# Rounding the quantised own tiles on GpSimd instead of VectorE

## The chip, the cores and the metric

The kernel runs on the 8 cores of one Trainium2 chip. Every core runs the same program on its own data, and no core waits for another. The metric is the device time of the slowest core, in microseconds (us). Names: PE is TensorE, DVE is VectorE, ACT is ScalarE, POOL is GpSimd, SP is the engine whose queue issues most loads. SBUF is the on-chip memory, 128 partitions wide; PSUM takes what PE writes.

## The reference

A transformer layer on `x` of shape (4, 2048, 2048), fp32. Cut to what matters:

```
xn   = layernorm(x)
s    = attention(layernorm(xn), Wq, Wkv, Wout)   # 16 heads, one shared key and value head
g    = silu(FFN(xn))                             # 8-bit activations, ternary weights
x    = x + s * g

act_quant(x):  scale = 128 / max(|x|, over a token);  xq = clip(round(x * scale), -128, 127) / scale
```

The FFN quantises each token of `xn` to integers of 8 bits before it multiplies with the ternary gate and up weights. Rounding to an integer is done by adding and subtracting 12582912.0 (MAGIC) in fp32; the integers are exact in bf16.

## The kernel before

Each core owns 1024 tokens (half of one batch entry) in 8 tiles of 128 tokens, and also reads the other 8 tiles of its batch entry, since keys and values need all 2048 tokens. The program has stage 0 (tiles, queries, attention, output projection, and sums over the FFN weights), stage 1 (gate and up products) and stage 2 (down product). The change lies in the first part of stage 0, the loop over the own tiles 0 to 7 (some 125 us of the whole).

Every engine has its own program, in written order, and they meet at semaphores. What one own tile `i` needs:

- SP loads tile `i` into one of three buffers of `xt` (1 MB), and behind each such load two 1 MB slabs of FFN weights into the ring `wraw` of four, which ACT sums with `slab_sum_in_place`. `ldx(i + 3)` waits for `i_q >= i + 1`, that is until tile `i` has been rounded, and whatever stands behind it in SP's queue waits with it.
- VectorE: `moments` (L849, L854) of tile `i + 1`; copies `khT` (L903) and `aivB` (L907) of earlier tiles; `x_evict(i)` (L890), which takes the transposed tile out of PSUM into `xaT`; `rscales(i + 1)`; `quantize(i)`; `kv_evict(i)` (copies of keys and values, L898 and L899). The order is that of the loop at L937. For tile 7 the moments of tile 9 stand between `quantize` and `kv_evict`.
- `quantize(i)`: maximum (L870), four instructions on one column, scaling of the whole tile in place (L875), rounding to bf16 into one of two buffers `qb` (L878), and the diagonal `dg` (L882), 128x128 fp32, which waits until PE has used the one before (`i_bc`).
- ACT: `deviation(i + 1)`, `normalize(i + 1)` (two passes over the tile, L1229 and L1233), one slab sum, `iaT_evict(i - 1)` (L1239), `k_square(i)`, another slab sum.
- PE: transposes of the normalised tile (`x_transp`, L577), of the keys (`k_transp`, L585), the key and value products (`kv`, L562), then `xq_transp(i - 1)`: transposes of `qb` (L604) and the broadcast of `dg` (`qp<-dg,ones`, at L562) that sets `i_bc`. PE's transposes of tile `i + 1` wait for `iaT_evict(i - 1)`, since both use the PSUM tiles `tp`.
- GpSimd computes nothing. Its queue issues `wkv`, then `wq0` (4 MB read, converted to 2 MB on the way) when four tiles are normalised (`xab_rdy >= 4`), then `wq1` when ten are, and so on.

Of the kernel before, what the change touches and what calls it, by code (L numbers as in the profile page):

```python
# [13 lines left out]
ALU = mybir.AluOpType  # L14
# [5 lines left out]
DC, H, TT, TA, AC = 16, 16, 8, 16, 64  # L20
# [16 lines left out]
MAGIC = 12582912.0  # L37
# [15 lines left out]
def build_program():  # L53
    nc = bass.Bass("TRN2", target_bir_lowering=False)

    def din(name, shape, dt=F32):
        return nc.dram_tensor(name, list(shape), dt, kind="ExternalInput").ap()
# [5 lines left out]
    WqG = din("WqG", [4, 128, DC, 512])  # L63
# [18 lines left out]
    with es:  # L82
        def sbt(nm, shp, dt, st=es):
            return st.enter_context(nc.sbuf_tensor(nm, shp, dt))
# [7 lines left out]
        def sem(nm):  # L92
            return es.enter_context(nc.semaphore(nm))

        def sems(nm, n):
            return [sem(f"{nm}{i}") for i in range(n)]
# [17 lines left out]
        sclv = sbt("sclv", [128, 1], F32)  # L114
# [33 lines left out]
        wq0 = sbt("wq0", [128, DC, 512], BF16, pw)  # L148
# [8 lines left out]
        qb = sbt("qb", [128, 2, D], BF16, pa)  # L157
# [90 lines left out]
        ld_x, ld_ring, ld_wq, ld_wo = sems("ld_x", 5), sems("ld_ring", 4), sems("ld_wq", 2), sems("ld_wo", 4)  # L248
        ones_rdy, m_act, m_dve, m_sum, m_bc, m_thr = (sem("ones_rdy"), sem("m_act"), sem("m_dve"), sem("m_sum"),
                                                      sem("m_bc"), sem("m_thr"))  # L250
        var_rdy, std_rdy, nb_rdy, xab_rdy, xn_rdy = (sem("var_rdy"), sem("std_rdy"), sem("nb_rdy"),
                                                     sem("xab_rdy"), sem("xn_rdy"))
        xtr, xtr_ev, kv_mm, k_ev, v_ev, k_sq, k_tr, k_trev = (sem("xtr"), sem("xtr_ev"), sem("kv_mm"), sem("k_ev"),
                                                              sem("v_ev"), sem("k_sq"), sem("k_tr"), sem("k_trev"))
        k_std, k_sc = sem("k_std"), sem("k_sc")
        i_q, i_tr, i_trev, i_dg, i_bc, i_ai = (sem("i_q"), sem("i_tr"), sem("i_trev"), sem("i_dg"), sem("i_bc"),
                                               sem("i_ai"))
        q_mm, q_sq, q_ss, q_std, q_n, q_tr, q_trev = (sem("q_mm"), sem("q_sq"), sem("q_ss"), sem("q_std"),
# [21 lines left out]
        def end_stage(eng):  # L280
            eng.drain().then_inc(stage_end, 1)

        def begin_stage(eng, k):
            eng.wait_ge(stage_end, 5 * k)
# [60 lines left out]
        def x_buf(i):  # L345
            return i % 3 if i < TT else 3 + i - TT if i < TT + 2 else (i - 2) % 3

        def x_tile(i):
            return xe[:, x_buf(i) - 3, :] if x_buf(i) >= 3 else xt[:, x_buf(i), :]
# [160 lines left out]
        def gpsimd_prog(gpsimd):  # L510
            gpsimd.wait_ge(ld_x[0], 16)
            gpsimd.dma_start(out=wkv[:], in_=WkvG).then_inc(ld_wkv, 16)
            gpsimd.wait_ge(xab_rdy, 4)
            gpsimd.dma_start(out=wq0[:], in_=WqG[0]).then_inc(ld_wq[0], 16)
            gpsimd.wait_ge(xab_rdy, TT + 2)
            gpsimd.dma_start(out=wq1[:], in_=WqG[1]).then_inc(ld_wq[1], 16)
            gpsimd.wait_ge(q_mm, 8)
            gpsimd.dma_start(out=wq0[:], in_=WqG[2]).then_inc(ld_wq[0], 16)
            gpsimd.wait_ge(q_mm, 16)
            gpsimd.dma_start(out=wq1[:], in_=WqG[3]).then_inc(ld_wq[1], 16)  # L520
            gpsimd.wait_ge(q_mm, 32)
            gpsimd.wait_ge(q_trev, 32)
            gpsimd.dma_start(out=goB[:], in_=g_outB).then_inc(ld_go, 16)
            for g in range(4):
                gpsimd.wait_ge(s_exp, TA * (3 * g + 2))
                gpsimd.dma_start(out=wout[:, g * 4:(g + 1) * 4, :], in_=WoutG[g]).then_inc(ld_wo[g], 16)
            end_stage(gpsimd)

            begin_stage(gpsimd, 1)
            end_stage(gpsimd)  # L530

            begin_stage(gpsimd, 2)

            def ldsx(n):
                c = slice((n % 4) * 512, (n % 4 + 1) * 512)
                gpsimd.dma_start(out=sx[:, n % 2, 0, :], in_=s_scr[n // 4][:, c]).then_inc(ld_sx[n % 2], 16)
                gpsimd.dma_start(out=sx[:, n % 2, 1, :], in_=x_own[n // 4][:, c]).then_inc(ld_sx[n % 2], 16)

            gpsimd.wait_ge(ld_z1[2], 16)
            for i in range(NLATE):  # L540
                if i >= 3:
                    gpsimd.wait_ge(wl_q, i - 2)
                gpsimd.dma_start(out=wdr[:, i % 3, :], in_=WdT[8 * GLATE + i]).then_inc(ld_wl[i % 3], 16)
            gpsimd.wait_ge(wl_q, NLATE)
            gpsimd.dma_start(out=wd8e[:], in_=wd_scr[:, AC - QG:AC, :]).then_inc(ld_wd8[NG - 1], 16)
            for b in range(2):
                gpsimd.wait_ge(st_s[b], 16 * (TT // 2))
            ldsx(0)
            ldsx(1)
            for n in range(4 * NW):  # L550
                c = slice((n % 4) * 512, (n % 4 + 1) * 512)
                gpsimd.wait_ge(o_rdy, n + 1)
                gpsimd.dma_start(out=OUT[n // 4][:, c], in_=sx[:, n % 2, 1, :]).then_inc(st_o[n % 2], 16)
                if n + 2 < 4 * NW:
                    gpsimd.wait_ge(st_o[n % 2], 16 * (n // 2 + 1))
                    ldsx(n + 2)
            for b in range(2):
                gpsimd.wait_ge(st_o[b], 16 * 2 * NW)
# [270 lines left out]
        def vector_prog(vector):  # L829
            vq = Seq(vsem)  # L830

            def after(n):
                vector.wait_ge(vsem, n)
# [30 lines left out]
                                     ).then_inc(nb_rdy, 1)  # L864

            def quantize(i):
                b = i % 2
                xs = x_tile(i)
                vector.wait_ge(xn_rdy, i + 1)
                after(vq.at(vector.tensor_reduce(amaxv[:], xs, AX.X, ALU.max, apply_absolute_value=True)))  # L870
                after(vq.at(vector.tensor_scalar_max(amaxv[:], amaxv[:], EPS)))
                n = vq.at(vector.tensor_scalar_mul(ainv_all[:, i:i + 1], amaxv[:], 1.0 / 128.0))
                after(vq.at(vector.reciprocal(sclv[:], amaxv[:])))
                after(vq.at(vector.tensor_scalar_mul(sclv[:], sclv[:], 128.0)))
                after(vq.at(vector.tensor_scalar(xs, xs, sclv[:, 0:1], 127.0, ALU.mult, ALU.min)))  # L875
                if i >= 2:
                    vector.wait_ge(i_tr, 2 * (i - 1))
                vector.tensor_scalar(qb[:, b, :], xs, MAGIC, -MAGIC, ALU.add, ALU.add).then_inc(i_q, 1)  # L878
                after(n)
                if i:  # L880
                    vector.wait_ge(i_bc, i)
                vector.tensor_scalar_mul(dg[:], sid32[:], ainv_all[:, i:i + 1]).then_inc(i_dg, 1)  # L882
# [54 lines left out]
            for i in range(TT):  # L937
                moments(i + 1)
                if i:
                    k_evict(i - 1)  # L940
                if i >= 2:
                    a_evict(i - 2)
                x_evict(i)
                rscales(i + 1)
                quantize(i)
                if i == TT - 1:
                    moments(TT + 1)
                kv_evict(i)
# [123 lines left out]
            for oc in range(AC):  # L1072
                b = oc % 2
# [414 lines left out]
        block.vector(vector_prog)  # L1488
        block.scalar(scalar_prog)
        block.gpsimd(gpsimd_prog)  # L1490
        block.sync(sync_prog)
    return nc
# [53 lines left out]
```

## Time and profile before

| | us |
|---|---|
| median of 3 runs | 2282.22 |
| lowest and highest of them | 2261.89, 2544.25 |
| profiled execution | 2265.77 |
| its span, slowest core (core 0) | 2264.2 |
| spans of all cores | 2243.6 to 2264.2 |
| PE, DVE, ACT, POOL busy | 2040.7, 1482.3, 1365.7, 62.3 |

The span runs from the first to the last instruction of a core. The page cuts it into 40 slices of 56.6 us; the loop of the own tiles is the first two and a little more. In those slices PE is 3 and 5 tenths busy, DVE 6 and 8, ACT 5 and 7, and the DMA engines 8 and 9 tenths, with 250 and 296 GB/s. GpSimd's busy time is that of issuing loads.

### The profile page before, as it was taken

To read this page: it belongs to the slowest core of one execution; us is meant where nothing else is said; L and a number is where in the kernel's file an instruction comes from. 1 tells how busy PE (TensorE), PEld (TensorE's weight loads), DVE (VectorE), ACT (ScalarE), POOL (GpSimd) and SP (SyncE) were. 2 spreads that over 40 slices of the span, in tenths; PEclk is the share of its full clock that TensorE was granted. 3 is DMA by queue.
4 is the path that set the end of the run, shared out by engine and by line. 5 is a ranking of instruction groups with operands and counts; after the bars stand their busy time and mean duration, and the time that the engine had idled before them with its cause. 6 is when DMAs were issued, how large, how long until landed. Compare 5 with 4: busy or idle time off the path is not lost.

```text
span 2264.2 us, 32465 instructions; the slowest of 8 cores (2243.6 to 2264.2 us)
## 1 busy us (share of the span) xinstructions
PE 2040.7 (90%) x11204; PEld 1004.1 (44%) x11204; DVE 1482.3 (65%) x1442; ACT 1365.7 (60%) x1349; POOL 62.3 (3%) x119
## 2 busy tenths in 40 slices
PE   3578989999997999999999999999956798999997
PEld 2444446666443444444444444444422344444443
DVE  6885657667335666666669988888847566665651
ACT  5775589999664777677766666666634323333320
POOL 0000000000000000000000000000000011100111
PEclk8689999999998999999999999999987999999998
DMA  8997879998785999899977889998949444434322
GB/s 250 296 275 228 237 245 274 279 283 286 257 294 195 308 320 323 306 323 319 322 250 251 279 265 307 310 309 297 310 130 310 131 131 131 125 112 108 112 59 72
DMA packets 147839, 544.39 MB, mean 240 GB/s; under 512 B 11232, under 2 KB 76896, under 8 KB 95328
## 3 DMA queue, kind: packets, MB, share of 16 engines
q1 hardware_dynamic: 137264, 487.80, 65.8%
q0 software_dynamic: 10416, 54.53, 10.2%
q8 instruction: 93, 1.52, 0.3%
q14 instruction: 66, 0.54, 0.1%
HBM read 501.39 MB, written 58.72 MB: 247 GB/s over the span
## 4 chain that ended last, share of the span: by engine, by line
PE 66%; DMA 11%; DVE 8%; ACT 7%; issue 6%; SPq 0%; DVEq 0%; ACTq 0%; POOL 0%; POOLq 0%
PE pd L562 18%; PE pu L562 14%; PE pg L562 13%; PE pwo L562 5%; PE psS L562 4%; DMA wdraw<-WdT 4%; PE pav L562 4%; ACT attnU L1323 4%; PE qp L562 3%; DMA wraw<-WuT 3%; PE pzw L562 2%; PE pz L562 2%; DMA z1r<-z_scr 2%; DVE wd8s L1067 1%; DMA xt<-x_own 1%
## 5 line engine op out<-in xcount | busy, mean ns | idle before, releaser
L562 PE MATMUL pg<-iaT,wt 128*128 128x512 bf16 x2048 | 455.0, 380 | 15.7 <-DVE wt L1041 15.7
L562 PE MATMUL pu<-iaT,wt 128*128 128x512 bf16 x2048 | 454.6, 380 | 0.0
L1041 DVE SCALAR_TENSOR_TENSOR wt<-wraw,thrB,wsg 128x2048 fp8e4<-128x2048 f32 x128 | 295.6, 2347 | 38.2 <-ACT wsg L1354 37.9
L562 PEld LDWEIGHTS pg<-iaT,wt 128*128 128x128 fp8e4 x2048 | 200.8, 98 | 259.1 <-issue 19.1
L562 PEld LDWEIGHTS pu<-iaT,wt 128*128 128x128 fp8e4 x2048 | 200.9, 98 | 243.7 <-issue 3.9
L1323 ACT ACTIVATE attnU<-psS,ksc 128x1024 bf16<-128x1024 f32 x256 | 263.1, 1111 | 9.1 <-PE psS L562 7.1
L1354 ACT ACTIVATE wsg<-wraw,thrB 128x2048 bf16<-128x2048 f32 x128 | 249.8, 1993 | 16.9 <-DMA wraw<-WuT 8.8
L562 PE MATMUL pd<-wd,y2T 128*128 128x512 fp8e4 x1024 | 227.9, 380 | 0.0
L1361 ACT CAST yhi<-yv 128x1024 bf16<-128x1024 f32 x64 | 66.9, 1045 | 221.0 <-DVE yv L1097 221.0
L562 PE MATMUL pd<-wd8k,y2T 128*128 128x512 fp8e4 x768 | 178.0, 388 | 14.5 <-ACT sil L1408 11.0
L1429 ACT COPY z<-pzw 128x512 f32<-128x512 f32 x128 | 69.3, 588 | 186.2 <-PE pzw L562 186.0
L932 DVE TENSOR_REDUCE wabs<-wraw 128x1 f32<-128x2048 f32 x72 | 161.9, 2277 | 14.6 <-DMA wraw<-WuT 8.9
L562 PE MATMUL psS<-qhT,khT 128*128 128x512 bf16 x512 | 153.8, 382 | 18.0 <-ACT attnU L1323 14.5
L1112 DVE TENSOR_REDUCE zmg<-z 128x128 f32<-128x1024 f32 x56 | 106.2, 1897 | 78.9 <-ACT z L1429 77.5
L562 PEld LDWEIGHTS pav<-vT,attnU 128*128 128x128 bf16 x2048 | 133.7, 98 | 50.3 <-issue 2.0
L562 PE MATMUL pav<-vT,attnU 128*128 128x129 bf16 x2048 | 152.9, 220 | 0.5 <-ACT attnU L1323 0.4
L562 PEld LDWEIGHTS pd<-wd,y2T 128*128 128x128 bf16 x1024 | 100.5, 98 | 118.8 <-issue 1.3
L1420 ACT ACTIVATE y2T<-z,nmag 128x1024 bf16<-128x1024 f32 x64 | 73.5, 1148 | 128.2 <-DVE z L1134 123.5
L1055 DVE TENSOR_TENSOR z1st<-pz,z1st 128x1024 bf16<-128x1024 f32 x64 | 78.4, 1224 | 108.5 <-ACT z1st L1367 107.8
L562 PEld LDWEIGHTS pd<-wd8k,y2T 128*128 128x128 bf16 x768 | 76.3, 100 | 110.1 <-issue 23.6
L562 PE MATMUL qp<-wq,xaT 128*128 128x512 bf16 x512 | 123.0, 396 | 0.1
L1389 ACT ACTIVATE wdsg<-wdraw,thrB 128x2048 bf16<-128x2048 f32 x50 | 99.1, 1994 | 38.4 <-DMA wdraw<-WdT 38.4
(155 smaller groups left out, 2288.9 us busy)
## 6 DMA issues: line engine op xcount, KB each, us to landing
wraw<-WgT SPq DMA_DIRECT2D x126, 1024.0 KB, 10.4
wraw<-WuT SPq DMA_DIRECT2D x126, 1024.0 KB, 11.3
wdraw<-WdT SPq DMA_DIRECT2D x101, 1024.0 KB, 9.9
z_scr<-z1st SPq DMA_DIRECT2D x64, 512.0 KB, 5.5
z1r<-z_scr SPq DMA_DIRECT2D x64, 512.0 KB, 5.5
xt<-x_own SPq DMA_DIRECT2D x8, 1024.0 KB, 10.7
wq<-WqG POOLq DMA_DIRECT2D x4, 2048.0 KB, 20.1
wout<-WoutG POOLq DMA_DIRECT2D x4, 2048.0 KB, 19.9
```

Of the source, the lines that this page charges most:

```text
L562: return tensor.matmul(out, w, x, start=start, stop=stop, skip_group_check=skip)
L932: vector.tensor_reduce(slab_out(k), wraw[:, k % 4, :], AX.X, ALU.add, apply_absolute_value=True).then_inc(m_dve, 1)
L1041: vector.scalar_tensor_tensor(wt[:, oc % 2, mi, :, :], wraw[:, sl, :], thrB[:, mi:mi + 1], wsg[:, mi, :], ALU.is_gt, ALU.min, saturate=Fal ...
L1055: vector.tensor_sub(z1st[:, oc % 2, :, 1, :], pzw3, z1st[:, oc % 2, :, 0, :]).then_inc(z_lo, 1)
L1067: vector.scalar_tensor_tensor(wd8s[:, s % 2, :] if s >= 0 else wd8k[:, ternary_slabs[j], :], wd_tile(k), thrB[:, 2:3], wdsg[:, j % 2, :], ...
L1112: after(vq.at(vector.tensor_reduce(zmg[:], rows, AX.X, ALU.max, apply_absolute_value=True)))
L1323: scalar.activation(attnU[:, n % 8, :], psS[n % 2][:, :], AF.Exp, scale=ksc[:, n % TA:n % TA + 1]).then_inc(s_exp, 1)
L1354: scalar.activation(wsg[:, mi, :], wraw[:, sl, :], AF.Sign, bias=thrB[:, mi:mi + 1]).then_inc(w_sgn, 1)
L1361: scalar.copy(yhi[:, oc % 2, :], yv[:]).then_inc(y_hi, 1)
L1389: scalar.activation(wdsg[:, j % 2, :], wd_tile(k), AF.Sign, bias=thrB[:, 2:3]).then_inc(wd_sgn, 1)
L1420: scalar.activation(y2T[:, m % NY, :, :], z2[:, g, :].rearrange("p (q t) -> p q t", q=QG), AF.Identity, bias=nmag[:, 0:1]).then_inc(t_ev, 1)
L1429: scalar.copy(z2[:, g, hb * 512:(hb + 1) * 512], pzw[hb][:, :]).then_inc(z2_ev, 1)
```

## The change

VectorE's `quantize` ends its work on the tile with the scaling, which now raises a new semaphore `x_sc`. GpSimd waits for it and rounds the tile into `qb`; from tile 2 on it also waits until PE has transposed what `qb` held (`i_tr`). The rounding raises `i_q` as before, so PE and SP wait for the same semaphore, from another engine. VectorE goes from the scaling to the diagonal. On GpSimd the load of `wq0` no longer waits for `xab_rdy`; it stands in the program between the roundings of tiles 2 and 3.

```
         def gpsimd_prog(gpsimd):
             gpsimd.wait_ge(ld_x[0], 16)
             gpsimd.dma_start(out=wkv[:], in_=WkvG).then_inc(ld_wkv, 16)
-            gpsimd.wait_ge(xab_rdy, 4)
-            gpsimd.dma_start(out=wq0[:], in_=WqG[0]).then_inc(ld_wq[0], 16)
+            for i in range(TT):
+                if i == 3:
+                    gpsimd.dma_start(out=wq0[:], in_=WqG[0]).then_inc(ld_wq[0], 16)
+                gpsimd.wait_ge(x_sc, i + 1)
+                if i >= 2:
+                    gpsimd.wait_ge(i_tr, 2 * (i - 1))
+                gpsimd.tensor_scalar(qb[:, i % 2, :], x_tile(i), MAGIC, -MAGIC, ALU.add, ALU.add).then_inc(i_q, 1)
             gpsimd.wait_ge(xab_rdy, TT + 2)
...
             def quantize(i):
...
-                after(vq.at(vector.tensor_scalar(xs, xs, sclv[:, 0:1], 127.0, ALU.mult, ALU.min)))
-                if i >= 2:
-                    vector.wait_ge(i_tr, 2 * (i - 1))
-                vector.tensor_scalar(qb[:, b, :], xs, MAGIC, -MAGIC, ALU.add, ALU.add).then_inc(i_q, 1)
+                vector.tensor_scalar(xs, xs, sclv[:, 0:1], 127.0, ALU.mult, ALU.min).then_inc(x_sc, 1)
                 after(n)
                 if i:
                     vector.wait_ge(i_bc, i)
```

VectorE's instructions before, from the scaling of a tile to the eviction of the next one:

```order
L875 TENSOR_SCALAR xt<-xt,sclv 128x2048
L878 TENSOR_SCALAR qb<-xt 128x2048
L882 TENSOR_SCALAR dg<-sid,ainv_all 128x128
L898 CAST kst<-kvp 128x128
L899 CAST vT<-kvp 128x128
L849 BN_STATS stats<-xt 128x6 x4
L854 BN_AGGR stats<-stats 128x2
L903 COPY khT<-ktp 128x128
```

The same place in the changed kernel:

```order
L880 TENSOR_SCALAR xt<-xt,sclv 128x2048
L884 TENSOR_SCALAR dg<-sid,ainv_all 128x128
L900 CAST kst<-kvp 128x128
L901 CAST vT<-kvp 128x128
L855 BN_STATS stats<-xt 128x6 x4
L860 BN_AGGR stats<-stats 128x2
L905 COPY khT<-ktp 128x128
```

The rounding is gone between scaling and diagonal; nothing else has changed its place. GpSimd's queue before, from the load of `wkv` on, with the semaphores that each instruction waits for:

```order
L512 DMA wkv<-WkvG 128x4096 [waits ld_x0]
L514 DMA wq<-WqG 128x8192 [waits xab_rdy]
L516 DMA wq<-WqG 128x8192 [waits xab_rdy]
L518 DMA wq<-WqG 128x8192 [waits q_mm]
L520 DMA wq<-WqG 128x8192 [waits q_mm]
```

And in the changed kernel:

```order
L513 DMA wkv<-WkvG 128x4096 [waits ld_x0]
L520 TENSOR_SCALAR qb<-xt 128x2048 [waits x_sc] x2
L520 TENSOR_SCALAR qb<-xt 128x2048 [waits x_sc,i_tr]
L516 DMA wq<-WqG 128x8192
L520 TENSOR_SCALAR qb<-xt 128x2048 [waits x_sc,i_tr] x5
L522 DMA wq<-WqG 128x8192 [waits xab_rdy]
```

The first load of `wq` has three roundings ahead of it, and the second has all eight.

## Rows read from the trace of the kernel before

**Rows 1.** Chain that ended last, core 0: start us, us, what.
```profile
55.29 17.13 DMA xt<-x_own
...
86.07 1.92 PE tp L577 x16
...
88.55 0.87 DVE xaT L890
```
**Rows 2.** Timeline, tile 5 to 6: start us, us, engine, line, operation [idle before <-releaser].
```profile
91.45 2.09 ACT L1229 ACTIVATE xab<-xt,nbias,rstd 128x2048 bf16<-128x2048 f32 x1 [2.09 <-DVE nbias L863]
...
98.66 1.93 PE L577 MATMUL tp<-sid,xab 128*128 128x128 bf16 x16 [2.45 <-ACT iaT L1239]
...
100.80 0.23 DVE L903 COPY khT<-ktp 128x128 bf16<-128x128 bf16 x1 [0.20 <-PE ktp L585]
...
101.14 2.35 DVE L890 TENSOR_TENSOR xaT<-tp,gT 128x1024 bf16<-128x1024 bf16 x2
```
**Rows 3.** Waits of VectorE, 0 to 215 us: us in total, times, longest.
```profile
DVE khT L903 <- PE ktp L585: 1.6, 6, 0.4
```
**Rows 4.** Groups by line and form, VectorE, 0 to 200 us: busy us, mean ns.
```profile
L870 DVE TENSOR_REDUCE amaxv<-xt 128x1 f32<-128x2048 f32 x8 | 18.2, 2280 | 0.0
L875 DVE TENSOR_SCALAR xt<-xt,sclv 128x2048 f32<-128x2048 f32 x8 | 10.3, 1287 | 0.9
L878 DVE TENSOR_SCALAR qb<-xt 128x2048 bf16<-128x2048 f32 x8 | 9.8, 1226 | 1.3 <-DVE xt L875 0.9 <-PE tp L604 0.2
...
L882 DVE TENSOR_SCALAR dg<-sid,ainv_all 128x128 f32<-128x128 f32 x8 | 2.3, 282 | 0.1
```
**Rows 5.** Timeline: scaling, broadcast and diagonal of tiles 5, 6 and 7.
```profile
94.44 1.29 DVE L875 TENSOR_SCALAR xt<-xt,sclv 128x2048 f32<-128x2048 f32 x1
...
95.77 0.44 PE L562 MATMUL qp<-dg,ones 128*128 128x128 f32 x2
...
97.05 0.28 DVE L882 TENSOR_SCALAR dg<-sid,ainv_all 128x128 f32<-128x128 f32 x1
...
107.04 1.28 DVE L875 TENSOR_SCALAR xt<-xt,sclv 128x2048 f32<-128x2048 f32 x1
...
108.87 0.44 PE L562 MATMUL qp<-dg,ones 128*128 128x128 f32 x2
...
109.77 0.29 DVE L882 TENSOR_SCALAR dg<-sid,ainv_all 128x128 f32<-128x128 f32 x1
...
119.62 1.28 DVE L875 TENSOR_SCALAR xt<-xt,sclv 128x2048 f32<-128x2048 f32 x1
...
120.33 0.44 PE L562 MATMUL qp<-dg,ones 128*128 128x128 f32 x2
...
122.22 0.28 DVE L882 TENSOR_SCALAR dg<-sid,ainv_all 128x128 f32<-128x128 f32 x1
```
**Rows 6.** Timeline, 49 to 76 us: the loads of `wq0` and of tile 5.
```profile
49.53 2.09 ACT L1229 ACTIVATE xab<-xt,nbias,rstd 128x2048 bf16<-128x2048 f32 x1 [2.09 <-DVE nbias L863]
...
52.20 0.54 POOL L514 DMA_DIRECT2D wq<-WqG  x1 [43.41 <-ACT xab L1229]
...
52.53 1.29 DVE L875 TENSOR_SCALAR xt<-xt,sclv 128x2048 f32<-128x2048 f32 x1
...
55.29 0.33 SPq L401 DMA_DIRECT2D xt<-x_own  x1
...
72.51 2.47 DVE L849 BATCH_NORM_STATS2 stats<-xt 128x6 f32<-128x512 f32 x4 [3.80 <-DMA xt<-x_own]
...
75.60 1.91 ACT L1209 ACTIVATE wraw<-wraw 128x2048 f32<-128x2048 f32 x1 [5.22 <-DMA wraw<-WgT]
```
**Rows 7.** DMA queues, 56 to 58 us: packets, MB, share of 16 engines.
```profile
q0 software_dynamic: 17, 0.28, 80.0%
```
**Rows 8.** DMA queues, 60 to 68 us.
```profile
q1 hardware_dynamic: 64, 0.52, 17.6%
```
**Rows 9.** SP's loads of `xt` by source line, the load issued at 84.61 us.
```profile
DMA to landing us min/median/max: 6.6/6.6/6.6
```

More of the change, by code:

```diff
@@ L255, in build_program @@
         k_std, k_sc = sem("k_std"), sem("k_sc")
+        x_sc = sem("x_sc")
         i_q, i_tr, i_trev, i_dg, i_bc, i_ai = (sem("i_q"), sem("i_tr"), sem("i_trev"), sem("i_dg"), sem("i_bc"),
@@ L866, in quantize @@
             def quantize(i):
-                b = i % 2
                 xs = x_tile(i)
```

## The prediction

> **What bounds the kernel now.** I read the page first. The profiled execution took 2265.8 us (span 2264.2). PE is 90% busy over the whole, but only 3 and 5 tenths in the first two of 40 slices, and the edit lies wholly there: own tiles 0 to 7, up to about 125 us. The DMA engines are 8 and 9 tenths busy in the same slices. So the question is what sets the pace of the tile rounds there, and I read, in this order, the chain of work that ended last, the timeline of the rounds, what instructions of one kind take, and the DMA queues by stretch.
>
> The chain of work [rows 1] is to show one thing: which instructions of a round are on it. From tile 4 to tile 5 it goes through PE's transposes (86.07) to VectorE's `xaT` eviction (88.55), not through the rounding. Where the rounding of tile 2 has just ended, there stand 17.13 us of a load of `xt` (55.29).
>
> The timeline gives the period: `xaT` of tile 5 starts at 88.55 [rows 1] and of tile 6 at 101.14 [rows 2], so 12.6 us. VectorE looks full in it. But its `khT` copy at 100.80 had waited 0.20 us for PE's `ktp` transpose, which ends a second loop: ACT normalises tile 6 from 91.45 on (two passes of 2.09 us), sums a slab and copies `iaT` (some 4 us more), then PE transposes tile 6 (98.66 + 1.93) and the keys. VectorE waited so for `ktp` 6 times, 1.6 us in all [rows 3]. **Two loops of nearly one length bind the round, and the one through ACT and PE is the longer by 0.2 us.** Work taken from VectorE alone therefore shows only where that other loop is not met.
>
> **The change, part by part.**
>
> *Taken from VectorE:* 8 roundings of 1226 ns [rows 4]; with the gap between dependent instructions the diagonal comes 1.44 us after the end of the scaling (tile 6: 107.04 + 1.28 = 108.32, then 109.77 [rows 5]), and without a rounding at once: up to 1.3 us a tile, 10 us in all. What of it lies on the path:
> - Tiles 0 to 6: hidden, by the loop above. I count 0. With that cover gone it would be 7 x 1.3 = 9 us; nothing in the change shortens the loop through ACT and PE.
> - Tile 7: `kv_evict` comes behind the moments of tile 9 here, and those right behind the diagonal, so VectorE's own row of work sets when the next transposes get their keys. The scaling ends at 119.62 + 1.28 = 120.90, PE's broadcast of the tile before at 120.33 + 0.44 = 120.77, so the diagonal can start at 120.9 where it started at 122.22 [rows 5]. **-1.3 us.**
>
> *Added on GpSimd:* 8 roundings of 128x2048 fp32 to bf16. The trace has no GpSimd arithmetic, so I bound one from the same tile on other engines: not under VectorE's 1.23 us, which moves two elements a pass (slope below); VectorE's reduction of the tile, one element a pass, is 2.28 us [rows 4], ACT's pass 2.09 us [rows 2]; twice the reduction, 4.6 us, is my upper end. I take 2.3 us, the rate of one element a pass. The start of GpSimd behind another engine's semaphore: ACT's xab(3) began at 49.53 and takes 2.09 us, so it ended at 51.62, and GpSimd's load started at 52.20, 0.58 us later [rows 6]. So `qb` is ready 0.58 + 2.3 = 2.9 us after the scaling, against 1.4 us before: 1.5 us late (0.4 to 3.8).
> The Trainium skill, "GPSIMD Engine Reference", section 3.1, gives 1.03 cycles an element at 1.2 GHz for a body of at most two operations; an estimate from it is 1.76 us, with which the sum below would be about 1.6 us smaller. No run so far shows it.
>
> *Who waits for `qb`.* PE's transposes of it come a whole round later (behind the next tile's eviction and key-value products; a period is 12.6 us): hidden, even at 4.6 us. Not hidden is SP's queue: `ldx(i + 3)` waits for `i_q`, and behind it stand two slab loads.
>
> *Moved on GpSimd's own queue:* the load of `wq0`, 4 MB read. It started at 52.20, after xab(3); now it stands behind the rounding of tile 2, which can end at 52.53 + 1.29 (the end of its scaling) + 0.58 + 2.3 = 56.7. That is 4.5 us later, and the load of tile 5 goes from 55.29 to 56.8, 1.5 us later [rows 6]. Now the DMA: from 56 to 58 us there are packets of `wq0` alone (queue q0; none of q1, the tiles' and slabs' queue [rows 7]), and from 60 to 68 us q1 has only 17.6% of the engines [rows 8]. So tile 5, issued at 55.29, lands at 72.4, when `wq0` is done; VectorE waits 3.80 us for it, and ACT 5.22 us for the slab behind it [rows 6]. **This is the one wait of the stretch that DMA ends, and both edits push work into it.** In the new order q1 is empty from 56 us at the latest (I take 55.3, the end of tile 2's rounding before, which is an estimate) until tile 5's first packets. A load that meets a short queue takes 6.6 us [rows 9], of which 1 MB at the 300 GB/s and more of the page's busy slices is 3; of the rest I put 2 us ahead of the first packet: 56.8 + 2 = 58.8. The engines idle 58.8 - 55.3 = 3.5 us in which they worked before, and all that lands behind is late by this: tile 5 and the slab. Bounds: 1.5 us (only tile 5's issue counts) and 4.5 us (all of `wq0`'s delay). **+3.5 us.** This wait also takes up any lateness of rounds 2 and 3, since the landing does not hang on them. `wq0` itself is read first behind tile 8's transposes, over 40 us after it lands: hidden. `wq1` waits for xab(9), two tiles after the last rounding: unchanged.
>
> *The diagonal against the rounding.* VectorE's scaling takes 1287 ns for 2048 elements, the diagonal 282 ns for 128: 1005 ns for 1920, 0.52 ns an element. The reduction takes 2280 ns for 2048, 1.11 ns an element. So the diagonal too goes at double rate out of SBUF [rows 4], and it now runs beside GpSimd reading and writing SBUF. No row shows whether this holds either. Bounds: 0, or the diagonal stands until the rounding ends. It only matters where PE's broadcast comes after the rounding has started: tile 5 (broadcast 95.77 + 0.44 = 96.21; rounding could start at 95.73 + 0.58 = 96.31, a tie) and tile 6 (109.31 against 108.32 + 0.58 = 108.90) [rows 5]. Held, tile 6's diagonal starts at 108.32 + 2.88 = 111.20 instead of 109.77, and the moments queued behind it, with `khT` and the `xaT` eviction, come as late: 1.4 us. Tile 5: 98.61 instead of 97.05, less the 0.2 of slack, 1.4 us. I take both as held: **+2.8 us** (0 to 3 x 3.7 = 11 us, with a rounding of 4.6 us and tile 7 held too).
> The Trainium skill speaks against the change here: "SBUF — State Buffer", section "Who interferes with whom", says that VectorE in a mode that uses both of its port pairs and GpSimd lock each other out for a whole instruction, whichever starts first. By it the term is 2.8 us, without it 0; no run so far shows it.
>
> **Sum:** -1.3 + 3.5 + 2.8 = +5.0 us. 2265.8 + 5.0 = 2270.8, say 2271. The profiled execution lies between the lowest (2261.9) and the median (2282.2) of the runs shown; they differ among themselves by more than the sum.
>
> **Rivals.**
> - *No holding.* The engines do not disturb each other: -1.3 + 3.5 = +2.2 us, 2268. For it: no row shows a clash. Against: the double rate of both instructions.
> - *The tile passes the weights.* Tile 5 and its slab are through before `wq0`'s packets start (those come some time after the issue). Then the waits of 3.8 us at tile 5 go, and with tile 7: -3.8 - 1.3 = -5.1 us, 2261. Against: tile 5 is issued in the same moment as `wq0`, and a lead of at least 3 us, its own transfer, is needed; `wq0` issued at 52.20 had the engines to itself by 56 [rows 7].
> - *Slower: the rounding on GpSimd is long.* Above some length each round is scaling + 0.58 + X + the rest: the diagonal starts 0.58 + X after the scaling against 1.44, so a round costs X - 0.86 more. 8 rounds and the load's shift (1.2 + X) make 9X - 5.7; that passes 2% (45 us) at X = 5.6 us, 2.5 times the reduction. At 6 us: +48, 2314. Against: the instruction has one input and two additions.
> - *Nothing to see.* The lateness is smaller than reckoned and tile 7 pays for it: 2266.
>
> **Chances:** forecast 0.48, no holding 0.20, tile passes 0.12, nothing 0.16, long rounding 0.04. The range runs from 2258 (the passing tile, and a little of the runs' spread) to 2290 (held diagonals with 4.6 us: 5.8 + 11 - 1.3 = +15.5, or a run as high as the median shown). All but the long rounding stay within 2%, about what a measurement of this kernel can tell from no change: 0.95; slower 0.04; faster 0.01.
>
> **What would show it.** Right: a GpSimd rounding of about 2.3 us, SP's load of tile 5 near 56.8 and `wq0` near 56.7, VectorE's wait for tile 5 grown from 3.8 to about 7 us, the `khT` wait for PE in most rounds grown to about 1 us, a diagonal of tile 6 that starts or ends when GpSimd's rounding ends. Wrong: tile 5 landing before 70 us; a round of tiles 1 to 6 under 12.4 us, which would mean that the ACT–PE loop isn't the binding one; a rounding over 4.6 us.

## The result, and the profile after

The changed kernel is slower: 2281.74 us against 2264.98 us (medians of 18 runs each), ratio 1.0076 with a 95% interval of 1.006 to 1.0092, so +17 us. The ratio leaves out the runs in which the cores of a die ran longer at a lower clock.

The prediction's number, 2271, was 5 us above its own start of 2265.8; the loss is more than three times that. The profiled execution has a span of 2280.2 us, on core 1.

First what GpSimd and VectorE spend on the moved work. Groups by line and form of the changed kernel, core 1: busy us, mean ns | idle before.

```profile
L520 POOL TENSOR_SCALAR qb<-xt 128x2048 bf16<-128x2048 f32 x8 | 56.7, 7092 | 74.2 <-DVE xt L880 68.5 <-PE tp L610 5.7
...
L884 DVE TENSOR_SCALAR dg<-sid,ainv_all 128x128 f32<-128x128 f32 x8 | 20.9, 2612 | 2.9 <-PE qp L568 2.8
```

The rounding takes 7.09 us, where VectorE took 1.23 [rows 4] and the prediction took 2.3. The diagonal takes 2612 ns in the mean, where it took 282. The timeline of tile 2 shows both, and what stands behind them (start us, us, engine, line, operation):

```profile
46.37 2.34 DVE L892 TENSOR_TENSOR xaT<-tp,gT 128x1024 bf16<-128x1024 bf16 x2
...
52.26 1.29 DVE L880 TENSOR_SCALAR xt<-xt,sclv 128x2048 f32<-128x2048 f32 x1
...
53.76 7.08 POOL L520 TENSOR_SCALAR qb<-xt 128x2048 bf16<-128x2048 f32 x1 [5.57 <-DVE xt L880]
...
53.98 0.44 PE L568 MATMUL qp<-dg,ones 128*128 128x128 f32 x2
54.53 6.40 DVE L884 TENSOR_SCALAR dg<-sid,ainv_all 128x128 f32<-128x128 f32 x1 [0.98 <-PE qp L568]
...
58.26 2.67 DVE L900 CAST kst<-kvp 128x128 bf16<-128x128 f32 x1
...
58.66 2.46 DVE L855 BATCH_NORM_STATS2 stats<-xt 128x6 f32<-128x512 f32 x4
...
60.80 0.59 POOL L516 DMA_DIRECT2D wq<-WqG  x1
60.92 0.33 SPq L402 DMA_DIRECT2D xt<-x_own  x1
...
61.34 0.85 SPq L394 DMA_DIRECT2D wraw<-WgT  x2
...
61.91 2.35 DVE L892 TENSOR_TENSOR xaT<-tp,gT 128x1024 bf16<-128x1024 bf16 x2
...
69.33 7.08 POOL L520 TENSOR_SCALAR qb<-xt 128x2048 bf16<-128x2048 f32 x1 [7.94 <-DVE xt L880]
...
72.19 2.47 DVE L855 BATCH_NORM_STATS2 stats<-xt 128x6 f32<-128x512 f32 x4 [2.34 <-DMA xt<-x_own]
...
84.35 1.91 ACT L1211 ACTIVATE wraw<-wraw 128x2048 f32<-128x2048 f32 x1 [11.28 <-DMA wraw<-WgT]
...
86.96 0.17 DVE L868 RECIPROCAL rstd<-sqv 128x2 f32<-128x2 f32 x1 [8.90 <-ACT sqv L1223]
```

PE's broadcast ends at 54.42, the diagonal starts at 54.53, 0.8 us after GpSimd has started to round, and ends with that rounding at 60.9. The copy `kst` behind it ends with it too, at 60.93: it takes 2.67 us, where it took 0.28. The round from one `xaT` eviction to the next is 61.91 - 46.37 = 15.5 us, against 12.6 [rows 1, 2]. SP's load of tile 5 leaves at 60.92 and `wq0` at 60.80, where they left at 55.29 and 52.20 [rows 6]. Tile 5 still lands at 72.1, as before, ahead of `wq0` (22.0 us from issue to landing, so 82.8), and VectorE's wait for it is smaller, 2.34 us here and none on the seven other cores. What is late is the slab behind it: ACT waits 11.28 us for it where it waited 5.22 [rows 6], and VectorE 8.90 us for ACT. The chain that ended last (start us, us, what) goes here from the rounding to that slab:

```profile
53.76 7.09 POOL qb L520
61.34 22.87 DMA wraw<-WgT
```

The cores differ by up to 20 us in their spans, so I use a second measure below: when a core starts its first score product (`psS`), the end of the part that the change touches. The view by tile of `psS` shows it, on core 1 of the kernel before:

```profile
L562 PE MATMUL psS<-qhT,khT x194: 376/378/631, 293.8 to 399.4; 128*128 128x512 bf16 x194
```

and of the changed kernel:

```profile
L568 PE MATMUL psS<-qhT,khT x148: 376/378/631, 319.2 to 399.4; 128*128 128x512 bf16 x148
```

The mean of that start over the eight cores is 296.6 us before and 315.2 us after: +18.6 us. The loss is made ahead of the attention. Of it 11.6 us are there when VectorE evicts tile 7, and 3.5 us come in the round from there to the eviction of tile 8 (19.3 us on each core, against 15.9), where the diagonal of tile 7 is held on all eight cores. The last 3.5 us come later; no run takes them apart.

### The profile page after: what moved, and what is told of

Same layout as the page of the kernel before. It is cut to its first block, busy times and chain, and to the rows that moved or that the text cites. A ratio compares the mean times of both kernels' runs of the same rounds, so it can differ in the third digit from the quotient of the medians.

```text
span 2280.2 us, 32464 instructions; the slowest of 8 cores (2259.6 to 2280.2 us)
## 1 busy us (share of the span) xinstructions
PE 2043.5 (90%) x11204; PEld 1005.2 (44%) x11204; DVE 1484.4 (65%) x1434; ACT 1368.0 (60%) x1349; POOL 118.7 (5%) x127
## 3 DMA queue, kind: packets, MB, share of 16 engines
q0 software_dynamic: 10416, 54.53, 9.8%
## 4 chain that ended last, share of the span: by engine, by line
PE 65%; DMA 11%; DVE 9%; ACT 7%; issue 6%; POOL 1%; SPq 0%; DVEq 0%; ACTq 0%; POOLq 0%
PE pd L568 18%; PE pu L568 14%; PE pg L568 14%; PE pwo L568 5%; DMA wdraw<-WdT 4%; PE psS L568 4%; PE pav L568 4%; ACT attnU L1325 3%; DMA wraw<-WgT 3%; PE pzw L568 2%; PE qp L568 2%; DMA z1r<-z_scr 2%; PE pz L568 2%; DVE wd8s L1069 1%; DMA wraw<-WuT 1%
## 5 line engine op out<-in xcount | busy, mean ns | idle before, releaser
L1043 DVE SCALAR_TENSOR_TENSOR wt<-wraw,thrB,wsg 128x2048 fp8e4<-128x2048 f32 x128 | 295.6, 2348 | 34.7 <-ACT wsg L1356 34.6
```

What stands on the lines that cost most here:

```text
L1043: vector.scalar_tensor_tensor(wt[:, oc % 2, mi, :, :], wraw[:, sl, :], thrB[:, mi:mi + 1], wsg[:, mi, :], ALU.is_gt, ALU.min, saturate=Fal ...
```

## The experiments

Three suspects: **H**, the held diagonals; **L**, the loads that wait for the rounding; **W**, the place of `wq0`. Each run is the changed kernel with one or more of them undone, against the kernel before, 5 rounds. "Held" is the number of diagonals over 1 us in the profiled execution, a mean over cores; "start" is the mean start of the attention, and in brackets its distance from 296.6.

| run | H undone | L undone | W undone | ratio (95%) | held | start, us |
|---|---|---|---|---|---|---|
| changed kernel | | | | 1.0076 (1.0060 to 1.0092) | 4.0 | 315.2 (+18.6) |
| e1 | | | x | 1.0087 (1.0069 to 1.0106) | 4.9 | 316.7 (+20.1) |
| e2 | x | | | 1.0062 (1.0043 to 1.0081) | 0 | 316.7 (+20.1) |
| e10 | x | | x | 1.0052 (1.0033 to 1.0071) | 0 | 312.4 (+15.8) |
| e6 | | x | | 1.0121 (1.0050 to 1.0193) | 5.8 | 311.8 (+15.2) |
| e11 | | x | x | 1.0083 (1.0053 to 1.0113) | 5.2 | 311.3 (+14.7) |
| e9 | x | x | | 0.9970 (0.9941 to 1.0000) | 0 | 295.6 (-1.0) |
| e5 | x | x | x | 1.0037 (0.9974 to 1.0100) | 0 | 295.4 (-1.2) |

The runs e5 to e8 had wide intervals, so there the start of the attention carries the reading. Each start is a mean over the cores of one profiled execution and has no interval; I read no difference of two or three us between rows of this table.

**W alone (e1).**

```
-                if i == 3:
+                if i == 2:
+                    gpsimd.wait_ge(xab_rdy, 4)
                     gpsimd.dma_start(out=wq0[:], in_=WqG[0]).then_inc(ld_wq[0], 16)
```

> The changed kernel with one thing undone: the load of wq0 stands ahead of the rounding of tile 2 on GpSimd's queue and waits for the fourth normalised tile, as before the change. The changed kernel took 17 us more than the one before. Theory W (slabs 7 and 8 land late, since they now stand behind or beside wq0): the cost falls to some +8 us, ratio 1.0035. Theory L (SP's loads wait for a rounding of 7.1 us) and theory H (diagonals held beside the rounding): it stays at +14 to +17 us, ratio 1.006 to 1.0075, and ACT still waits over 5 us for a slab in the rounds of tiles 4 and 5.

Nothing came back. The place of `wq0` by itself is not the cost. What it changes is who waits: with `wq0` at 48 to 53 us, VectorE waits for tile 5 again, 4.1 to 6.0 us on five cores, and ACT's waits for slabs in those rounds are 4.7 us at most, where I had expected over 5.

**H alone (e2).** The even tiles get a diagonal of their own, `dge`.

```
-                if i:
-                    vector.wait_ge(i_bc, i)
-                vector.tensor_scalar_mul(dg[:], sid32[:], ainv_all[:, i:i + 1])
+                if i >= 2:
+                    vector.wait_ge(i_bc, i - 1)
+                vector.tensor_scalar_mul((dge, dg)[i % 2][:], sid32[:], ainv_all[:, i:i + 1])
```

> The changed kernel with two buffers for the diagonal in turn, so that VectorE never waits for PE's broadcast and writes the diagonal right behind the scaling, before GpSimd has started to round. Theory H (the held diagonal, 3 to 6 of 8 on a core, 6.4 us each, is the main cost): no diagonal over 0.3 us, and the cost falls from +17 to +5 us or less, ratio under 1.0025. Theory L (the loads): no held diagonal, but +12 us or more, ratio 1.005 or more, as the tiles and slabs go out as late as before.

No diagonal is held, and the attention starts as late as ever. Theory H, that they are the main cost, fell as I had put it. In place of the held diagonals stand waits for slabs. The waits of ACT, 0 to 215 us, core 6 of this run (us in total, times, longest):

```profile
ACT wraw L1214 <- DMA wraw<-WgT: 37.7, 8, 15.7
```

In the changed kernel, whose rounds the diagonals draw out, the same row of the same core is smaller:

```profile
ACT wraw L1211 <- DMA wraw<-WgT: 16.1, 4, 7.5
```

**L alone and all three, first try (e3, e4).** A fourth buffer `xf` for the own tiles, in memory that is free until tile 8; SP's load of tile `i + 3` waits for the scaling of tile `i`. In all runs with this buffer VectorE also waits, before it evicts tile 8, for the last rounding, since `xoT` takes the place of `xf`.

```
-            return i % 3 if i < TT else 3 + i - TT if i < TT + 2 else (i - 2) % 3
+            return (0, 1, 2, 5)[i % 4] if i < TT else 3 + i - TT if i < TT + 2 else (i - 2) % 3
...
                 held = max([j for j in range(i) if x_buf(j) == x_buf(i)], default=-1)
+                if 3 <= i < TT or TT + 2 <= i < TT + 5:
+                    sync.wait_ge(x_sc, i - 2 if i < TT else i - 4)
                 if 0 <= held < TT:
                     sync.wait_ge(i_q, held + 1)
```

> The changed kernel with a fourth buffer for the own tiles, and SP's load of the next tile goes out when VectorE has scaled the tile three before it, not when GpSimd has rounded it: loads leave at about the times they left before the change. Theory L: the cost falls from +17 to +6 us or less, ratio under 1.003, and ACT's waits for slabs fall to those of before (11 us in all up to 215 us). Theory H: it stays at +12 us or more, ratio 1.005 or more, with 3 to 6 diagonals of over 6 us on a core.

> All three together: wq0 early, two diagonals, four tile buffers; GpSimd still rounds for 7.1 us a tile. If the cost has no fourth part, this is no slower than the kernel before (ratio 0.999 to 1.001), and faster by the 1.3 us of tile 7 at most, since the loop through ACT and PE still binds the round at 12.4 to 12.6 us. A ratio over 1.003 would show a fourth part.

e3 gave 1.0086 (1.0060 to 1.0111), e4 1.0050 (1.0031 to 1.0069), starts of 318.5 and 309.4 us. Both are spoilt by a fault of mine, and it is a small picture of theory L. SP's queue in e4, core 1:

```profile
85.79 0.49 SPq L410 DMA_DIRECT2D xe<-x_oth  x1
116.00 0.33 SPq L410 DMA_DIRECT2D xt<-x_oth  x1
116.42 0.85 SPq L400 DMA_DIRECT2D wraw<-WgT  x2
```

With four buffers and the old rule for the later tiles, tile 10 took the buffer of tile 6 and waited for a rounding two tiles later than meant; the slabs behind it left at 116.42, where they leave at 95.60 on the same core of e5. e5 and e6 put it in the place of tile 4 (`(i - 1) % 3`).

> The run with all three parts had a fault of its own: with its buffers the load of tile 10 took the place of tile 6, waited for that rounding and left at 116.0 us instead of about 97, with the slabs behind it; up to there its rounds had the 12.6 us of the kernel before, with no held diagonal. Here tile 10 takes the place of tile 4. If the three parts (held diagonals, held loads, wq0) are the whole cost, this is level with the kernel before: ratio 0.998 to 1.001, first product of the attention at about the time before (294 to 301 us by core). If a fourth part remains it stays at 1.004 or more.

> Only the loads freed from the rounding (four tile buffers, tile 10 in the place of tile 4); wq0 and the single diagonal stay as in the changed kernel. Theory L (the late loads are most of it): ratio 1.003 or less. Theory H (the held diagonals are enough for most of the cost by themselves): 4 to 6 diagonals of 6.4 us a core, each a longer round, ratio 1.006 to 1.008.

e5: the attention starts 1.2 us earlier than in the kernel before, so no fourth part shows there. The ratio, 1.0037, lies above the expected 0.998 to 1.001, but its interval (0.9974 to 1.0100) holds them; it settles nothing. e6: the loads leave on time, some six diagonals of 6.4 us a core are held, and +15.2 us remain. Its ratio came out above the expected 1.006 to 1.008, which its interval holds.

**The other pairs (e9 to e11).**

> Two diagonals and loads that don't wait for the rounding; wq0 stays behind the rounding of tile 2 (issued at about 57 to 60 us instead of 52). The two singly left the first product of the attention 20 us (diagonals) and 15 us (loads) late as a mean over cores, with all three parts it came 1 us early. Theory P (diagonal and loads are two covers of one another, either alone is enough to lose the time; wq0 is minor): mean start within 5 us of the 296.6 us of the kernel before, ratio 0.998 to 1.003. Theory W (wq0's place is a part of its own): 8 us late or more.

> Two diagonals and wq0 early, but the loads still wait for the 7.1 us rounding. Theory P: the late loads alone cost most of it: mean start of the attention 12 us late or more, ratio 1.004 to 1.008. If wq0 was what made the loads late: under 6 us.

> Loads freed and wq0 early, one diagonal: only the held diagonals are left. Theory P: 4 to 6 of them a core at 6.4 us, each making its round some 3 us longer (15.6 us instead of 12.6), mean start of the attention 10 to 16 us late, ratio 1.004 to 1.008. If held diagonals are harmless by themselves: under 4 us.

The starts of the attention came out as theory P had them; the ratios of e9 (0.9970) and e11 (1.0083) lie just outside what was expected, with intervals that reach into it. With both H and L undone the time is back, wherever `wq0` stands. With either left, 15 to 20 us are lost. The two don't add: with L undone some 15 us are left, with H undone 16 to 20, with neither 18.6 and 20.1.

**Is it the double rate? (e12).** The diagonal reads the identity from PSUM.

```
+            mm(idp[:, 0:128], sid32[:], sid32[:], True, True).then_inc(id_rdy, 1)
...
-                vector.tensor_scalar_mul(dg[:], sid32[:], ainv_all[:, i:i + 1])
+                vector.tensor_scalar_mul(dg[:], idp[:, 0:128], ainv_all[:, i:i + 1])
```

> The changed kernel, but VectorE reads the identity for the diagonal out of PSUM, where PE puts it once at the start, instead of SBUF; nothing else is changed and the diagonal may still fall beside GpSimd's rounding. If the diagonal is held because it reads SBUF at double rate, as the scaling does: no diagonal over 0.4 us in any round, though several start during a rounding, and each takes some 0.35 us; the time is that of the run with two diagonals alone (ratio 1.004 to 1.008), since the loads stay late. If VectorE is held beside GpSimd whatever it reads, 3 to 6 diagonals of 6.4 us remain.

Tile 2 in its timeline, core 5:

```profile
54.48 7.08 POOL L524 TENSOR_SCALAR qb<-xt 128x2048 bf16<-128x2048 f32 x1 [5.57 <-PE tp L614]
...
55.14 0.35 DVE L890 TENSOR_SCALAR dg<-idp,ainv_all 128x128 f32<-128x128 f32 x1 [0.88 <-PE qp L572]
```

The diagonal starts 0.66 us into the rounding and takes 0.35 us. No diagonal of any core is over 1 us in this run. So VectorE is held for what the instruction reads, not for running beside GpSimd. Nor is every read of SBUF held: in the changed kernel's timeline above, the statistics of tile 5 (72.19, reading `xt` in SBUF at 2.47 us for 2048 elements, 1.2 ns each) run beside the rounding of tile 3 and take as long as before [rows 6]. What remains is the double rate out of SBUF. The time, 1.0063 (1.0043 to 1.0082), is that of e2, as expected: the loads stay late, and the attention starts at 316.2 us (+19.6).

**The size alone (e7).** GpSimd rounds 640 of 2048 columns.

```
-                gpsimd.tensor_scalar(qb[:, i % 2, :], x_tile(i), MAGIC, -MAGIC, ALU.add, ALU.add).then_inc(i_q, 1)
+                gpsimd.tensor_scalar(qb[:, i % 2, 0:640], x_tile(i)[:, 0:640], MAGIC, -MAGIC, ALU.add, ALU.add).then_inc(i_q, 1)
```

> The changed kernel, but GpSimd rounds only 640 of the 2048 columns of each tile; the rest of the buffer is set to zero once, so this part of the quantised tile is left out. At 3.46 ns a column the rounding takes 2.2 to 2.5 us, the length that the prediction took. If the prediction's mechanisms were right and only the length was wrong, this comes out at its +5 us: ratio 1.000 to 1.004, with held diagonals of under 2 us. If the cost doesn't hang on the length, it stays at 1.006 or more.

```profile
L521 POOL TENSOR_SCALAR qb<-xt 128x640 bf16<-128x640 f32 x8 | 18.8, 2346 | 100.4 <-DVE xt L883 90.1 <-PE tp L612 10.3
```

2346 ns, the length that the prediction had taken. The ratio is 0.9985 (0.9939 to 1.0031), which can't be told from none; the start of the attention is 301.5 us, +4.9. So some 14 of the 18.6 us hang on the length. The prediction's sum was +5.0, but the parts are not its parts. No diagonal is held for longer than 0.75 us in all, and ten of the thirteen rounds of tiles 0 to 6 with one over 0.4 us take the usual 12.6 to 12.8 us, so the +2.8 us of held diagonals are missing. VectorE's wait for tile 5 is 2.2 us at most, not 7; ACT's wait for the slab behind it is 5.9 to 10.1 us, against 5.2 to 7.2 before. At the eviction of tile 5 the cores are 1.8 us late in the mean, at that of tile 8 1.6 us, and the other 3.3 us come behind it, where the prediction had nothing.

**The wait that was there before (e8).** In the kernel before, `wq0` waits for the seventh normalised tile instead of the fourth.

```
-            gpsimd.wait_ge(xab_rdy, 4)
+            gpsimd.wait_ge(xab_rdy, 7)
```

> The kernel before, with one number changed: the load of wq0 waits for the seventh normalised tile instead of the fourth, so it goes out at about 93 us instead of 52. If its 4 MB beside tile 5 and slab 7 cause the two waits at 72 to 76 us (3.8 us of VectorE, 5.2 us of ACT), these go and the kernel gains some 3 to 4 us, ratio 0.998 to 0.999, unless the same bytes delay the slabs of the rounds after 93 us by as much (ratio 1.000 to 1.002).

The ratio is 0.9974 (0.9929 to 1.0018), a change that can't be told from none. The start of the attention is 4.2 us later, not earlier, and ACT's longest wait for a slab is 11.3 us: the bytes are as much in the way later on. Moving this load is no gain.

## Why the prediction was wrong

**The step that failed is the length of the rounding.** "I take 2.3 us", with 4.6 as upper end; it is 7.09 us. I had bounded an operation of an engine that computed nothing in the trace by rows of two other engines, and took their dearest rate, doubled, for a limit. Nothing bound it. e7 shows what the length was worth: with 2.35 us the attention starts 4.9 us late, with 7.09 us 18.6 us. That +4.9 stands so near the predicted +5.0 is luck, as its parts are others (above). The estimate drawn from the Trainium skill, "GPSIMD Engine Reference", section 3.1, 1.76 us, was further off still. The two lengths measured here give (7082 - 2346) / (2048 - 640) = 3.36 ns a column, which is 4.0 cycles at the page's 1.2 GHz, not 1.03.

Point by point, in the order of the prediction:

- *Two loops of nearly one length, the rounding hidden in tiles 0 to 6.* Right. Where nothing else disturbs the rounds, VectorE's relief turns into waits for PE's `ktp`, and the rounds stay near 12.6 us. VectorE's waits in e9, core 7, against 1.6 us in all before [rows 3]:

```profile
DVE khT L915 <- PE ktp L599: 8.4, 7, 2.0
```

- *The start of GpSimd, 0.58 us.* Too long: the scaling ends at 52.26 + 1.29 = 53.55 and the rounding starts at 53.76. The 0.58 us were read from a load.
- *Tile 7, -1.3 us.* Right where the diagonal is free. From the eviction of tile 7 to that of tile 8 it is 15.9 us in the kernel before and 14.6 us on every core of e5, and 14.6 to 14.7 us on the one core each of e1, e6 and e11 on which tile 7's diagonal is not held. In the changed kernel it is held on all eight (6.80 us on core 1), and the same stretch takes 19.3 us: +3.5 instead of -1.3.
- *The load of tile 5 and `wq0`, +3.5 us.* Half right. Both leave later, by 5.6 and 8.6 us, and the DMA-ended wait grows. But tile 5 isn't what is late: it overtook `wq0`, landed at 72.1 as before, and VectorE's wait shrank from 3.80 to 2.34 us instead of growing to 7. For the tile itself the rival of the passing tile was right, with the chance of 0.12; not for the slab. The slab behind it pays, 5.22 to 11.28 us. And e1 shows that the place of `wq0`, which I had counted for most of this term, gives nothing back alone: what matters is that SP's whole queue, all slabs with it, waits for every rounding (e2, e10: +20.1, +15.8 us, with no diagonal held).
- *The held diagonal, +2.8 us.* The mechanism was right, to the cause. The rule of the Trainium skill, "SBUF — State Buffer", section "Who interferes with whom", agrees: a diagonal that reads SBUF at double rate stands 6.4 us beside the rounding, the same one from PSUM 0.35 us (e12). One that starts first is not held: all 64 of e2 take 0.28 us. GpSimd's record starts 0.15 to 0.23 us after the scaling in either case, so these traces show no wait of GpSimd for a diagonal. The size was off: 4 held of 8 instead of 2, each for up to 7 us. And its price was wrong at the predicted length too, as the next point says.
- *Rival of the long rounding.* I gave it 0.04, and its formula, 9X - 5.7, would give 58 us at 7.09. Measured is 17. Its error: it let the diagonal's whole delay lengthen every round. Only half of the diagonals were held, and a held round costs 15.5 - 12.6 = 2.9 us here. While the diagonal and the copies behind it stand until the rounding ends (60.93), VectorE's statistics of the next tile run beside it (58.66 to 61.12 in the same timeline, 2.46 us as ever), so that 1.1 us after the rounding the next eviction can start. A held round thus takes the rounding and 15.5 - 7.1 = 8.4 us; by that estimate holding is free below some 4 us of rounding, and the +2.8 us at 2.3 us should have been 0, as e7 shows.
- *The range and the chances.* The median lies in the range only because that had been stretched for the spread of runs and for a rounding of 4.6 us. The forecast was +0.2%; the loss of 0.76% is more than three times that, and what made it is the mechanism that had 0.04.

## What to carry to other kernels

Before work is moved to GpSimd, measure one such instruction there; rows of VectorE and ACT gave no upper bound here (1.23 and 2.09 us against 7.09). Then look at who waits for its result through a queue: here the work left VectorE, where a second loop of nearly the same 12.6 us hid all but 0.2 us of the gain, and set the semaphore on which all loads stand some 5.6 us later (60.92 against 55.29). If it must run beside VectorE, keep VectorE's double-rate SBUF instructions ahead of it (a second buffer does that) or let them read PSUM, and give the loads a buffer that doesn't wait for it. Here one of the two alone won back little or nothing, and both together (e9) only brought the time back to that of the kernel before.

## What the runs showed of the hardware

- GpSimd's two-addition pass, fp32 to bf16 on 128 partitions, takes 7.08 us for 2048 columns and 2.35 for 640: 3.36 ns a column and some 0.2 us fixed.
- A held VectorE instruction holds the copies behind it as well. In the 24 held rounds of tiles 0 to 6 of the changed kernel the record of the first copy starts 3.1 to 4.3 us after the diagonal, but always 2.6 us before the rounding ends, takes 2.67 us and ends with the diagonal. The statistics behind the copies take their usual 2.46 us meanwhile and end 0.3 us after the rounding in 23 of the 24. Why was not tried.
- Two losses that each cost 15 to 20 us cost 18.6 us together, so that undoing either looked useless.
